# A routed layer that scatters its outputs to token rows, and a capacity layer with reordered tables

## The edit

The blocks of the routed layer are merged into one. Six groups of shared units run ahead of the block loop (24 units) and 8 units after it. The row table has a 129th column that holds the token's number; it is scattered with the row. After each of 38 blocks GpSimd scatters the outputs to their token rows by that column, and at the end eight plain loads bring them in token order. The capacity layer's tables have token row `p * 32 + n` for tile n and partition p in place of `n * 128 + p`, the first of the two sums begins as the residual instead of zeros, the operands of the pick matmul are bf16, and the last block works in eight parts with one addition each.

```diff
+REAL = (TOK + (EXP1 - 1) * (P - 1)) // P
...
-    EARLY = 5
-    xs = nc.dram_tensor("ex_xs", (BLOCKS * P, D), F32, kind="Internal").ap()
-    ys = nc.dram_tensor("ex_ys", (BLOCKS * P, D), F32, kind="Internal").ap()
+    EARLY, SLOTS, WIDE = 6, 8, D + 1
+    xs = nc.dram_tensor("ex_xs", (BLOCKS * P, WIDE), F32, kind="Internal").ap()
+    yt = nc.dram_tensor("ex_yt", (TOK + BLOCKS * P, D), F32, kind="Internal").ap()
...
-        S = sb("S", [P, NT, D])
-        idx = sb("idx", [P, 4], I32)
-        row = sb("row", [P, 4, D])
-        out = sb("out", [P, 4, D])
+        S = sb("S", [P, 4 * EARLY, D])
+        row = sb("row", [P, NT, WIDE])
+        rx = sb("rx", [P, SLOTS, WIDE])
+        out = sb("out", [P, SLOTS, D])
+        tok = sb("tok", [P, NT], I32)
...
+            sp.dma_start(xs, t["c_rows"]).then_inc(z_out, 16)
...
-                sp.wait_ge(zeroed, 1)
-                sp.dma_start(xs.rearrange("(b p) d -> p b d", p=P), zero[:, :].unsqueeze(1).broadcast_to([P, BLOCKS, D])).then_inc(z_out, 16)
...
-                sp.wait_ge(experts_in, 48)
+                sp.wait_ge(scattered, 16 * NT)
+
+                def load(b, s, n):
+                    wait_past(sp, y_out[s], 16 * n)
+                    sp.dma_start(rx[:, s, :], xs[bass.ds(P * b, P), :]).then_inc(x_in[s], 16)
+
+                run(sp, [(6, load)])
+                load(REAL, REAL % SLOTS, REAL // SLOTS)
+                for s in range(SLOTS):
+                    sp.wait_ge(y_out[s], 16 * len(range(s, BLOCKS, SLOTS)))
+                for g in range(G):
+                    sp.dma_start(row[:, 4 * g:4 * g + 4, 0:D], yt[512 * g:512 * g + 512, :].rearrange("(j p) d -> p j d", p=P)).then_inc(y_in[g], 16)
...
-                def scatter(i, s, n):
+                pool.wait_ge(numbered, 1)
+                for i in range(NT):
                     pool.wait_ge(given, i + 1)
-                    wait_past(pool, carried, i)
-
-                    pool.tensor_tensor(spare[:, :], zero[:, 0:1], zero[:, 0:1], ALU.add).then_inc(carried, 1)
-                    pool.indirect_dma_start(xs, bass.IndirectOffsetOnAxis(ap=idx[:, s:s + 1], axis=0), row[:, s, :], None).then_inc(scattered[s], 16)
-
-                pipelined(pool, NT, [(0, scatter)], period=4)
-                for s in range(4):
-                    pool.wait_ge(scattered[s], 16 * NT // 4)
+                    pool.indirect_dma_start(xs, bass.IndirectOffsetOnAxis(ap=pos[:, i:i + 1], axis=0), row[:, i, :], None).then_inc(scattered, 16)
+
+                for g in range(EARLY):
+                    pool.wait_ge(s_written, g + 1)
+                    mine = m.X[:, 4 * g:4 * g + 4, :]
+                    pool.tensor_tensor(mine, mine, S[:, 4 * g:4 * g + 4, :], ALU.add).then_inc(x_shared, 1)
+
+                def send(b, s, n):
+                    pool.wait_ge(x_in[s], 16 * n + 16)
+                    pool.wait_ge(y_taken, b + 1)
+                    to = bass.IndirectOffsetOnAxis(ap=rx[:, s, D:WIDE].bitcast(I32), axis=0)
+                    pool.indirect_dma_start(yt, to, out[:, s, :], None).then_inc(y_out[s], 16)
+
+                for b in range(REAL):
+                    send(b, b % SLOTS, b // SLOTS)
+                s, n = REAL % SLOTS, REAL // SLOTS
+                pool.wait_ge(x_in[s], 16 * n + 16)
+                to = bass.IndirectOffsetOnAxis(ap=rx[:, s, D:WIDE].bitcast(I32), axis=0)
+                pool.indirect_dma_start(yt, to, rx[:, s, 0:D], None).then_inc(y_out[s], 16)
...
+                run(act, [(1, take_x), (0, silu_block), (-2, take_y)])
+
+                for q in LATE:
+                    shared_silu(act, q, q % 2)
...
+                run(pe, [(1, turn), (0, up), (-1, turn_h), (-2, down)])
+
+                pe.wait_ge(hb_ready, REAL)
+                pe.wait_ge(ht_ready, REAL)
+                for q in LATE:
+                    shared_up(pe, q, q % C, q // C)
...
-                def give(i, s, n):
-
-                    wait_past(dve, scattered[s % 4], 16 * (2 * n + s // 4))
-                    dve.tensor_copy(idx[:, s % 4:s % 4 + 1], pos[:, bass.ds(i, 1)])
-                    dve.tensor_scalar(row[:, s % 4, :], m.X[:, bass.ds(i, 1), :].rearrange("p a d -> p (a d)"), m.mean[:, bass.ds(i, 1)],
-                                      m.rstd[:, bass.ds(i, 1)], ALU.subtract, ALU.mult).then_inc(given, 1)
-
-                def step(k, i0, q0):
-
-                    for s in range(8):
-                        give(i0 + s, s, k)
-                        if s % 2:
-                            shared_product(dve, q0 + s // 2, s // 2 % 2)
-                step(0, 0, ON_POOL)
-                with dve.Fori(1, NT // 8) as k:
-                    step(k, 8 * k, ON_POOL + 4 * k)
-
-
+                q = ON_POOL
+                for i in range(NT):
+                    dve.tensor_scalar(row[:, i, 0:D], m.X[:, i, :], m.mean[:, i:i + 1],
+                                      m.rstd[:, i:i + 1], ALU.subtract, ALU.mult).then_inc(given, 1)
+                    while q < UNITS and (q - ON_POOL + 1) * NT <= (i + 1) * (UNITS - ON_POOL):
+                        shared_product(dve, q, q % 2)
+                        q += 1
+
+                dve.wait_ge(down_done, UNITS)
...
-        m.part = "exb"
...
-                def store(b, s, n):
-                    sp.wait_ge(y_taken, b + 1)
-                    sp.dma_start(ys[bass.ds(P * b, P), :], out[:, s, :]).then_inc(y_out[s], 16)
-
-                run(sp, [(4, load), (-2, store)])
-                for s in range(4):
-                    sp.wait_ge(y_out[s], 16 * len(range(s, BLOCKS, 4)))
...
-        m.part = "exg"
...
-                def gather(i, s, n):
-                    pool.wait_ge(asked, i + 1)
-                    wait_past(pool, combined, i - 3)
-                    wait_past(pool, carried, i)
-                    pool.tensor_tensor(spare[:, :], zero[:, 0:1], zero[:, 0:1], ALU.add).then_inc(carried, 1)
-                    pool.indirect_dma_start(row[:, s, :], None, ys, bass.IndirectOffsetOnAxis(ap=idx[:, s:s + 1], axis=0)).then_inc(gathered[s], 16)
-
-                pipelined(pool, NT, [(0, gather)], period=4)
...
-                    mine = S[:, bass.ds(i, 1), :].rearrange("p a d -> p (a d)")
-                    dve.scalar_tensor_tensor(mine, row[:, s % 4, :], weight[:, bass.ds(i, 1)], mine, ALU.mult, ALU.add).then_inc(combined, 1)
...
+                def add_late(g):
+                    dve.wait_ge(down_done, C * g + C)
+                    dve.wait_ge(combined, 4 * g + 4)
+                    mine = m.X[:, 4 * g:4 * g + 4, :].rearrange("p j d -> p (j d)")
+                    dve.tensor_tensor(mine, mine, psH[:, g % 2, :], ALU.add).then_inc(late_added, 1)
+
+                def measure(i):
                     dve.wait_ge(combined, i + 1)
-                    mine = m.X[:, bass.ds(i, 1), :]
-                    dve.tensor_tensor(mine, mine, S[:, bass.ds(i, 1), :], ALU.add).then_inc(x_added, 1)
-
-                def measure(i, s, n):
-                    dve.wait_ge(x_added, i + 1)
+                    wait_past(dve, late_added, i // 4 + 1 - EARLY)
                     dve.bn_stats(m.stats[:, i, :], m.X[:, i, :])
 
-                pipelined(dve, NT, [(3, ask), (0, product), (0, combine), (-1, residual), (-2, measure)], period=8)
+                shared_product(dve, UNITS, UNITS % 2)
+                for i in range(NT):
+                    g = i // 4
+                    if i % 4 == 0:
+                        dve.wait_ge(y_in[g], 16)
+                        dve.wait_ge(x_shared, min(g + 1, EARLY))
+                    mine = m.X[:, i, :]
+                    dve.scalar_tensor_tensor(mine, row[:, i, 0:D], weight[:, i:i + 1], mine, ALU.mult, ALU.add).then_inc(combined, 1)
+                    if i < 3 * (len(LATE) - 1) and i % 3 == 2:
+                        q = UNITS + 1 + i // 3
+                        shared_product(dve, q, q % 2)
+                    if 2 <= i < 4 * EARLY + 2:
+                        measure(i - 2)
+                for g in range(EARLY, G):
+                    add_late(g)
+                for i in range(4 * EARLY, NT):
+                    measure(i)
...
-    rows = nc.dram_tensor("cap_rows", (TOK + P, ROW), F32, kind="Internal").ap()
-    accs = [nc.dram_tensor(f"cap_acc{n}", (TOK + P, D), F32, kind="Internal").ap() for n in range(ACCS)]
-    tiles_of = lambda table: table[0:TOK, :].rearrange("(n p) d -> n p d", p=P)
+    rows = nc.dram_tensor("cap_rows", (TOK + NT + P, ROW), F32, kind="Internal").ap()
+    accs = [nc.dram_tensor(f"cap_acc{n}", (TOK + NT + P, D), F32, kind="Internal").ap() for n in range(ACCS)]
+    tiles_of = lambda table: table[0:TOK, :].rearrange("(p n) d -> n p d", n=NT)
...
-        DT = sb("DT", [P, EXP3 // 4, P])
+        DT = sb("DT", [P, EXP3 // 4, P], BF16)
...
-                    for acc in accs:
-                        sp.dma_start(acc.rearrange("(n p) d -> p n d", p=P), zero[:, :].rearrange("p (n d) -> p n d", d=D)).then_inc(z_out, 16)
```

(175 more changed lines are left out.)

13 lines of the change are left out of this document (6 added, 7 removed).

## The computation

```python
# second layer, TOPK = 2, so one routed expert is used
up = einsum('btd,edh->ebth', x, w_up)            # E - 1 = 7 experts, hidden 512
gate = silu(einsum('btd,edh->ebth', x, w_gate))
exp_out = einsum('ebth,ehd->ebtd', up * gate, w_down)
sel = (topk_idx[..., 0][None] == arange(E - 1)[:, None, None])
out = ALPHA * topk_vals[..., 0:1] * einsum('ebt,ebtd->btd', sel, exp_out)
return out + x @ ws_up * silu(x @ ws_gate) @ ws_down
# fourth layer: E = 64, K = 8, CAP = 128, hidden 64
pos = cumsum(one_hot(e)) - 1                      # place of a token in its expert, in token order
valid = pos < CAP
buf = zeros((E, CAP + 1, h)).at[e, where(valid, pos, CAP)].set(x[token])[:, :CAP]
y = einsum('eci,eih->ech', silu(g) * u, w_down)
out = zeros((n, h)).at[token].add(y_slots * w_slot[:, None])
```

## The kernel as it stood

| what | us |
|---|---|
| time, median of 3 | 2104.02 |
| the profiled execution's own time | 2103.53 |
| its span in the profile | 2101.6 |
| busy: TensorE matmul / VectorE / ScalarE / GpSimd | 1615.8 / 1420.2 / 786.4 / 820.8 |
| scatter of the routed layer, first and last issue | 722.5, 768.1 |
| loads of the 39 sorted blocks, first issue | 773.5 |
| gather back of the routed layer, first and last issue | 907.5, 950.0 |
| accumulating stores of the capacity layer, first and last issue | 1871.8, 2069.9 |
| loads of the two sums, first and last issue | 2076.9, 2086.5 |

### Its profile

The page is one execution under the profiler, slowest core; times in us unless marked ns, Lnnn a source line. Parts: engine busy times, 40 slices in busy tenths (PEclk is TensorE's granted clock), DMA queues, the critical chain, the costliest instruction groups (busy, mean ns, idle before and its releaser), DMA issues. The chain is left out here.

```text
span 2101.6 us, 46036 instructions
## 1 busy us (share of the span) xinstructions
PE 1615.8 (77%) x14574; PEld 1131.0 (54%) x14579; DVE 1420.2 (68%) x3509; ACT 786.4 (37%) x1658; POOL 820.8 (39%) x809
## 2 busy tenths in 40 slices
PE   5999935634888879986885999639998887179992
PEld 4777732223666646654763444327776666055551
DVE  6888867766787644466886999666556687953332
ACT  4555524687333323323433887400000443122221
POOL 3888804294332250063320000015554331037883
PEclk9999987855899799996997999859999799555555
DMA  5333304900111511111114777137774121334446
GB/s 140 80 79 79 78 24 131 274 1 21 40 47 30 179 41 43 40 41 49 54 40 83 304 314 301 48 85 280 275 257 144 45 57 55 97 69 82 81 82 148
DMA packets 242439, 226.80 MB, mean 108 GB/s; under 512 B 105698, under 2 KB 225314, under 8 KB 234914
## 3 DMA queue, kind: packets, MB, share of 16 engines
q1 hardware_dynamic: 217042, 154.96, 24.6%
q10 hardware_dynamic: 10960, 55.87, 7.6%
q0 software_dynamic: 14336, 14.69, 3.9%
HBM read 129.94 MB, written 92.90 MB: 106 GB/s over the span
## 5 line engine op out<-in xcount | busy, mean ns | idle before, releaser
L643 POOL TENSOR_TENSOR at_KM<-at_K,at_mask 128x512 f32<-128x512 f32 x96 | 99.8, 1040 | 307.0 <-PE at_psS L668 244.1
L718 ACT ACTIVATE at_ET<-at_psT 128x512 f32<-128x512 f32 x192 | 114.6, 597 | 248.9 <-PE at_psT L677 248.9
L2012 POOL TENSOR_TENSOR gr_work<-gr_ring 128x512 f32<-128x512 f32 x96 | 121.5, 1277 | 104.3 <-DVE gr_work L2048 97.1
L753 DVE TENSOR_REDUCE at_mx<-at_psS 128x16 f32<-128x1024 f32 x96 | 117.6, 1225 | 57.1 <-PE at_psS L668 56.8
L2101 PEld LDWEIGHTS gr_psY<-gr_wd,gr_work 128*128 128x128 f32 x1024 | 134.8, 196 | 38.7 <-DVE gr_work L2048 22.3
L2101 PE MATMUL gr_psY<-gr_wd,gr_work 128*128 128x128 f32 x1024 | 142.4, 283 | 10.2 <-DVE gr_work L2048 10.1
L400 POOL TENSOR_TENSOR at_E<-at_Z,at_mx 128x512 f32<-128x512 f32 x128 | 130.8, 1043 | 44.1 <-PE at_psT L445 28.4
L690 PE MATMUL at_psO<-at_VZ,at_ET 128*64 128x18 f32 x3072 | 111.9, 216 | 39.9 <-ACT at_ET L718 39.8
L677 PE MATMUL at_psT<-kept_ident,at_Z 128*128 128x128 f32 x768 | 132.4, 298 | 10.4 <-DVE at_Z L766 5.2
L690 PEld LDWEIGHTS at_psO<-at_VZ,at_ET 128*64 128x64 f32 x3072 | 103.1, 143 | 58.4 <-ACT at_ET L718 37.0
L1934 PE MATMUL gr_psV<-kept_xT,gr_wu 128*128 (+1 forms) x256 | 125.9, 592 | 0.8 <-ACT gr_V L1803 0.8
(11 more groups left out here) (550 smaller groups left out, 4195.1 us busy)
## 6 DMA issues: line engine op xcount, KB each, us to landing
gr_spill<-gr_ring SPq DMA_DIRECT2D x28, 1792.0 KB, 5.7
gr_ring<-gr_spill ACTq DMA_DIRECT2D x28, 1792.0 KB, 7.1
at_amask<-mask_Bx16xSxS_ff SPq DMA_DIRECT2D x128, 128.0 KB, 2.9
kv_values<-bit_VS SPq DMA_DIRECT2D x32, 432.0 KB, 6.6
at_VZ<-kv_values SPq DMA_DIRECT2D x96, 144.0 KB, 2.2
kv_keys<-bit_KS SPq DMA_DIRECT2D x8, 768.0 KB, 6.9
at_K<-kv_keys SPq DMA_DIRECT2D x96, 64.0 KB, 1.9
cap_acc<-cap_zero SPq DMA_DIRECT2D x2, 2112.0 KB, 12.6
```

The costliest lines, as they stand in the source:

```text
L643: pool.tensor_tensor(KM[:, s % 2, :, :], K[:, s, :].unsqueeze(1).broadcast_to([P, 4, P]), mask4[:, :].unsqueeze(2).broadcast_to([P, 4, P]) ...
L718: act.activation(ET[:, 4 * a:4 * a + 4, :].rearrange("p r q -> p (r q)"), psT[:, :], ACT.Exp, scale=QK_SCALE).then_inc(exped, 1)
L753: dve.tensor_reduce(mx[:, :].rearrange("p (g v) -> p g v", v=4), psS[:, :, 0:256].rearrange("p g (v k) -> p g v k", k=SEQ), AX.X, ALU.max) ...
L2012: pool.tensor_tensor(tp[:, s % 4, :], ring[:, s // 4, first, :], ring[:, s // 4, first + 1, :], ALU.mult).then_inc(pooled, 1)
```

## On the chip

The edit saved 1.6% of the run time.

The changed kernel took 2074.97 us, the median of four runs (2073.53 to 2077.84), against 2105.6 us before, now the median of four runs too: 0.9844 of the time, interval 0.9811 to 0.9876. (Each ratio is the recorded estimate with its 95% interval; it need not be the quotient of the two medians, which is 0.9855 here.) Measured again later, beside other kernels, it took 2081.72 us against 2106.09: 0.9875 (0.9849 to 0.99). The span of the profiled execution fell from 2101.6 to 2073.8 us.

The account below looks back on a forecast made before the run. It took TensorE to bound the block loop, GpSimd the capacity loop and busy queues the last block. Gains of 11 us (routed layer) and 6 us (last block) sum to 17, 2104 to 2087 us, range 2076 to 2098.

Parts of the forecast that it names:

- the routed layer's gain: Routed layer, from about 722 to 954 us: its end was to come near 943, 11 us gained.
- A shared unit: Routed layer, TensorE: 1.12 us each for up and gate products and 1.08 for down, 3.3 us a unit.
- The four units ahead of the loop: Ahead of the block loop: four more units add 13 us, removed waits return about 9, loop starts some 4 us later.
- The stage behind the loads: Behind the block loop: loads land from near 914, VectorE about 27 us beside TensorE's 26 us, end near 943.
- The last block: Last block, 25.6 us, queues 0.91 busy: 2 KB loads, one addition less per part, smaller last parts save 5 to 6 us.
- The capacity loop: Loop over the experts: set by GpSimd at 3.2 us per expert, so a faster pick on TensorE gains 0.
- Slower gathers from the spread rows: Capacity loop: gathers landing over 1 us later cost 0.5 us per expert, 32 us, about 2119 us; slower had chance 0.04.

## Afterwards

### Why the prediction was wrong

**The cause of the measured outcome.** The kernel took 0.9844 of the time before, 30.6 us less by the medians and 27.8 by the spans of the two profiled executions. 24.6 of these 27.8 are the routed layer, which fell from 251.3 to 226.7 us, and 3.5 the last block (24.7 to 21.2 us); the unchanged stages around nearly cancel. In the routed layer the main cause is that the stretch behind the block loop no longer goes at GpSimd's pace: 32 indirect loads by GpSimd, one every 1.4 us, which brought the expert outputs back in token order, gave way to a scatter inside the loop and eight plain loads. The stretch from the first to the last addition of the loaded rows fell from 41.3 to 19.9 us. With only those 32 loads put back, everything else of the change kept, that stretch was 39.0 us, the layer took 251.2 us again and the kernel 0.9975 of the time before (0.996 to 0.999). 19.1 of the 24.5 us that came back are the additions, which wait for the rows, and 3.8 are the end of the block of instructions, which then waits for GpSimd. This shows that nearly nothing is gained while those loads stand; it does not show that their going alone brings the whole 24.6 us, and rows of the kernel before speak against that (see the end of this section).

**The forecast** was 17 us faster, 2087 us, with a range of 2076 to 2098. The direction and the places were right, the size was not: 2074.97 us lies below the range. The repeated measurement, 2081.72 us, lies inside it, but the routed layer's gain was forecast as 11 us and is 23 to 25: three profiles of the changed layer have 226.7, 227.0 and 228.1 us, two of the unchanged one 251.3 and 251.2. That term was mis-sized in two stages, and a last block that gave less than forecast hid a part of it.

**A shared unit was priced at 3.3 us of TensorE; it is 2.6.** The price was the sum of the mean durations of its three groups of matmuls. But matmuls overlap their neighbours (the profile models their ends, so the distance of their starts is what it measures), as the timeline of after shows for one unit behind the loop:

```profile
916.99 1.05 PE L1357 MATMUL ex_psH<-ex_wd,ex_h 128*128 128x128 f32 x8
...
917.88 1.02 PE L1348 MATMUL ex_psU<-kept_xT,ex_wu 128*128 128x512 f32 x2
...
918.74 1.02 PE L1349 MATMUL ex_psG<-kept_xT,ex_wg 128*128 128x512 f32 x2
...
919.60 1.05 PE L1357 MATMUL ex_psH<-ex_wd,ex_h 128*128 128x128 f32 x8
```

1.05 + 1.02 + 1.02 is 3.09, but the next unit starts 2.61 us after this one. With four more units moved from behind the loop to ahead of it, the stage ahead grew by 10.4 us, 2.6 each. The Trainium skill says the same in "TensorE: Matmul & The Clock Gate", section "Step-by-step: what each phase is for": the drain of one matmul overlaps the fill of the next. The trace agrees: 0.86 us from start to start, 1.02 of duration.

**The four units ahead of the loop were counted in full, 13 us, against 9 us of waits given back; so the stage was to grow by 4 us, and it shrank by 2.1.** The waits are those of VectorE for earlier scatters. With them alone removed the stage fell from 71.7 to 65.9 us: 5.8 back, not 9. TensorE then stood idle for 7.69 us ahead of the first block, until the last scatter had landed, the block of instructions had ended and the first rows were loaded. The four units, 10.4 us of TensorE, made the stage only 3.7 us longer, since the gap shrank to 0.89 us. So the units were counted 9.3 us too dear and the waits 3.2 us too high, and the step missed by 6.1 us. The 3.7 us hold the merging of the blocks as well, which no run separates: with the border kept, the first load of sorted rows started 4.5 us after GpSimd's last scatter, in the changed kernel 1.3 us.

**The stage behind the loads, 32 additions with their statistics beside TensorE's last eight units, was given 29 us, up to 943; it took 23.0 (910.1 to 933.1).** Here too durations were added up. In the timeline of after:

```profile
911.73 0.33 DVE L1621 SCALAR_TENSOR_TENSOR kept_X<-ex_row,ex_weight,kept_X 128x128 f32<-128x128 f32 x1
911.98 0.28 DVE L1612 BATCH_NORM_STATS2 kept_stats<-kept_X 128x6 f32<-128x128 f32 x1
912.18 0.33 DVE L1621 SCALAR_TENSOR_TENSOR kept_X<-ex_row,ex_weight,kept_X 128x128 f32<-128x128 f32 x1
```

An addition and a statistics operation are 0.61 us of durations, and the next pair starts after 0.45. So VectorE needs 14.6 us for 32 pairs, not 20, and TensorE's units at 2.61 us set the pace: five of the products that VectorE does between the additions waited for their unit, 2.5 us in all. With four more units moved ahead it was one, 0.3 us, and the additions took 15.7 us instead of 19.9. "Perfetto Trace Analysis" of the Trainium skill, section "Optimizing Scalar/DVE Operations", states that part of a profiled latency overlaps the next instruction; the trace agrees for this pair. This step missed by 6.0 us. The remaining 1.5 us of the 13.6 that the layer gained beyond the forecast are in the loop and the landing of the loads.

**The last block was to save 6 us and saved 3.5.** It was right that it is bound by its transfers, which are busy over 0.9 of the time before and after. Loads in pieces of 2 KB in place of 512 bytes, eight parts in place of four and one addition less per part brought the rate over the block from 255 to 297 GB/s (6.3 MB in 24.7 and in 21.2 us), less than was forecast. Which of the three did it no run separates.

**The capacity loop was to gain nothing from the bf16 pick, and gained nothing:** 215.9 and 215.5 us, while TensorE's busy time in it fell from 187.8 to 156.9. Slower gathers from the spread rows, the forecast's way to a time 32 us longer, did not come: they landed in 2.7 us as before.

**What the other parts are worth.** The removed waits ahead of the loop, made alone in the kernel before, gave 0.9996 (0.9978 to 1.0014) of its time. Outside the stretch of the additions the layer lost only 3.2 us (24.6 less 21.4). That is not the worth of the four units moved ahead of the loop, since they shorten the additions too. No run has the plain loads and nothing else. What they alone could bring can be estimated from the waits for the loaded rows (us in total, times, longest), in the kernel before and then with the loads put back into the changed one:

```profile
DVE ex_S L1647 <- DMA ex_row<-ex_ys,ex_idx: 9.2, 17, 1.0
```

```profile
DVE kept_X L1624 <- DMA ex_row<-ex_yt,ex_tok: 23.6, 27, 4.8
```

In the kernel before VectorE stood only 9.2 of the 41.3 us waiting for rows; the rest it had work of its own, an index copy and an addition per tile that the change takes out, and more products between the additions. TensorE ended its twelve units at 941.5 us, 11.2 us before the last addition. So the plain loads alone would have given, by this estimate, some 9 to 11 of the 21.4 us. The rest needs the four units moved ahead and VectorE's lighter work per tile as well, and these count only once the indirect loads are gone. How the gain divides between them is open.

### What to carry to other kernels

When an engine that issues indirect transfers has idle time inside a long loop, put the reordering there, as a scatter to the final rows, so that what follows the loop is a few plain loads; here 38 scatters inside the loop cost nothing (3.16 us a block before and after) and 32 gathers behind it cost 19 us in the additions, and 3.8 more at the end of the block of instructions, where GpSimd was the last to leave. Price a repeated step by the distance of its starts in the timeline, never by the sum of its durations: here such sums of single rows were 18% (TensorE) and 34% (VectorE) too high, and the 3.3 us of the forecast 26%. Before charging work that is moved to another stage, look whether the engine will stand idle there; and ask which engine comes second, for it bounds what removing the first is worth.

### What the runs showed that was not expected

- The unchanged stages are not constant. The stretch behind the routed layer that begins with the attention took 179.4 and 187.5 us in two profiles of the same kernel, with a granted clock of 0.89 or 0.59 in its first 18.4 us. The attention ahead took between 150.4 and 158.0 us over all profiles, and the clock goes with it: 0.98 in the shortest, 0.91 in the longest. That is as much as some of the effects under study; 6 us less in one stage, from the removed waits of the scatter alone, did not show in the kernel's time.
- The norm stage of the routed layer took 21.2 to 21.3 us at a granted clock of 0.58 in three of the kernels and 23.9 to 24.0 in the other five, at 0.50. The changed kernel is among the latter, the kernel before among the former, so 2.7 us of the gain are lost here. Filling the sorted table in that stage is not the cause: one kernel with it took 21.3 us, and one without it 24.0. The cause stays open.
- GpSimd leaves a block of instructions late after indirect transfers: 2.9 us after the last of the 32 loads in the kernel before, 5.9 us after the last of the 71 indirect transfers of the changed layer, 8.5 us with the 32 loads put back behind them. The first two cost nothing, as VectorE left as late or later; the third held up the next layer by 3.8 us. What sets these times stays open.
